# Pairwise products of 24 fields: six streamed fields, two more product pages, and the product pass in two halves

### What is the reference?

```python
pairs = np.array(list(itertools.combinations(range(F), 2)))
pi, pj = pairs[:, 0], pairs[:, 1]
p = jnp.einsum('bpe,pef->bpf', x[:, pi, :], W) * x[:, pj, :]
```

### What does the change do?

The number of streamed fields goes from 4 to 6, so at most 18 fields instead of 20 stay in pages, and five fields instead of three are loaded a second time. VectorE's pass over a pair is two instructions of 1024 columns, each with its own signal; TensorE waits for the half of the old product that it is about to overwrite. The slots for split W go from 3 to 5, and those for loaded chunks of W (four pairs each) from 4 to 3.

```diff
--- before.py
+++ after.py
@@ -6,12 +6,13 @@
 
 P = 128
 BLOCK = 512
+HALF = 1024
 PAGES = 24
-STREAMED = 4
+STREAMED = 6
 X_SLOTS = 5
 W_CHUNK = 4
-W_SLOTS = 4
-SPLIT_SLOTS = 3
+W_SLOTS = 3
+SPLIT_SLOTS = 5
 
 POOL_BLOCKS = (0, 1, 3)
 DVE_BLOCK = 2
@@ -102,7 +103,8 @@
     F, E, B = x.shape
     plan = Plan(F)
     PAIRS, ROWS = len(plan.pairs), len(plan.rows)
-    NB = B // BLOCK
+    NB, HALVES = B // BLOCK, B // HALF
+    PER_HALF = NB // HALVES
     CHUNKS = PAIRS // W_CHUNK
     assert E == P and PAIRS % W_CHUNK == 0
 
@@ -164,11 +166,11 @@
             for q in range(PAIRS):
                 k = plan.piece_page[q]
                 if q < PAIRS - 1:
-                    sp.wait_ge(piece_done, q + 1)
+                    sp.wait_ge(piece_done, HALVES * (q + 1))
                     sp.dma_start(out[q], page[k][:]).then_inc(page_sent[k], 16)
                 else:
                     for b in range(NB):
-                        sp.wait_ge(piece_done, q + 1 + b)
+                        sp.wait_ge(piece_done, HALVES * q + 1 + b)
                         sp.dma_start(out[q, :, cols(b)], page[k][:, cols(b)]).then_inc(tail_sent[b], 16)
             for k in range(PAGES):
                 n = plan.stores[k] - (k == plan.piece_page[-1])
@@ -217,10 +219,11 @@
                 r = plan.row_of[q]
                 hi, lo, prods = w_hi[q % SPLIT_SLOTS], w_lo[q % SPLIT_SLOTS], prod_ps[q % 2]
                 pe.wait_ge(w_split, q + 1)
-                if q >= 2:
-                    pe.wait_ge(piece_done, q - 1)
                 for b in range(NB):
                     g = NB * r + b
+                    if q >= 2 and b % PER_HALF == 0:
+
+                        pe.wait_ge(piece_done, HALVES * (q - 2) + b // PER_HALF + 1)
                     if q == plan.first[r]:
                         if b == DVE_BLOCK:
                             pe.wait_ge(x_split_dve, r + 1)
@@ -244,7 +247,7 @@
                     act.wait_ge(page_sent[k], 16 * plan.load_after[f, nth])
                 if plan.load_freed[f, nth]:
 
-                    act.wait_ge(piece_done, plan.load_freed[f, nth])
+                    act.wait_ge(piece_done, HALVES * plan.load_freed[f, nth])
                 act.dma_start(page[k][:], x[f]).then_inc(x_loaded[f], 16)
 
             def round_w(q):
@@ -316,10 +319,13 @@
                     dve.wait_ge(page_sent[k], 16 * plan.page_stores[q])
                 if plan.piece_after[q]:
 
-                    dve.wait_ge(piece_done, plan.piece_after[q])
+                    dve.wait_ge(piece_done, HALVES * plan.piece_after[q])
                 if q < PAIRS - 1:
-                    dve.wait_ge(prod_ready, NB * (q + 1))
-                    nc.vector.tensor_tensor(page[k][:], prod_ps[q % 2][:], src[:], ALU.mult).then_inc(piece_done, 1)
+                    for h in range(HALVES):
+                        half = slice(h * HALF, (h + 1) * HALF)
+                        dve.wait_ge(prod_ready, NB * q + PER_HALF * (h + 1))
+                        nc.vector.tensor_tensor(page[k][:, half], prod_ps[q % 2][:, half], src[:, half],
+                                                ALU.mult).then_inc(piece_done, 1)
                 else:
                     for b in range(NB):
                         dve.wait_ge(prod_ready, NB * q + b + 1)
```

### What did one profiled run look like?

How to read it: one execution, slowest core, us unless ns; L and a number is a source line. 1 busy time by engine, 2 the same in 40 slices (tenths; PEclk the granted TensorE clock), 3 DMA queues, 4 the chain that set the end, 5 groups by cost and what they waited for, 6 DMA issues and landing times.

```text
span 834.8 us, 8982 instructions
## 1 busy us (share of the span) xinstructions
PE 787.0 (94%) x3312; PEld 613.9 (74%) x3312; DVE 653.4 (78%) x304; ACT 143.8 (17%) x377; POOL 231.7 (28%) x355
## 2 busy tenths in 40 slices
PE   4999999999999999898998989989989989989896
PEld 3777777777777777676776767767767767767674
DVE  1898888888888887786878868868858868868687
ACT  3332222122122121111212102111102111121012
POOL 5553333233132231121313113113113122121114
PEclk8999999999999999999999999999989999999998
DMA  8999999999999999999999999999989999999999
GB/s 337 380 419 421 424 423 424 421 419 424 418 424 421 423 420 424 420 423 417 426 394 410 412 386 390 397 369 387 398 352 382 389 392 396 389 364 384 427 426 365
DMA packets 54474, 336.40 MB, mean 403 GB/s; under 512 B 6048, under 2 KB 6048, under 8 KB 15904
## 3 DMA queue, kind: packets, MB, share of 16 engines
q1 hardware_dynamic: 41904, 295.72, 86.3%
q10 hardware_dynamic: 12528, 40.11, 12.6%
HBM read 46.40 MB, written 289.41 MB: 402 GB/s over the span
## 4 chain that ended last, share of the span: by engine, by line
PE 76%; DMA 15%; DVE 7%; issue 1%; SPq 0%; POOL 0%; ACT 0%; DVEq 0%; ACTq 0%
PE prod_ps L229 26%; PE prod_ps L231 25%; PE prod_ps L230 25%; DMA out_dram<-page 13%; DVE page L322 7%; DMA page<-x_dram 1%; DVE page L326 0%; DVE x_lo L300 0%; SPq L155 0%; POOL x_lo L194 0%; ACT x_hi L269 0%; DVEq L109 0%; POOL w_lo L186 0%; SPq L149 0%; SPq L145 0%
## 5 line engine op out<-in xcount | busy, mean ns | idle before, releaser
L322 DVE TENSOR_TENSOR page<-prod_ps,page 128x2048 f32<-128x2048 f32 x275 | 629.8, 2290 | 161.5 <-PE prod_ps L231 120.0
L229 PE MATMUL prod_ps<-x_hi,w_hi 128*128 128x512 f32 x1104 | 446.7, 405 | 40.1 <-DVE page L322 24.5
L230 PE MATMUL prod_ps<-x_lo,w_hi 128*128 128x512 f32 x1104 | 435.7, 395 | 0.0
L231 PE MATMUL prod_ps<-x_hi,w_lo 128*128 128x512 f32 x1104 | 435.5, 394 | 0.0
L229 PEld LDWEIGHTS prod_ps<-x_hi,w_hi 128*128 128x128 f32 x1104 | 209.4, 190 | 130.2 <-issue 60.5
L186 POOL TENSOR_TENSOR w_lo<-w_sb,w_hi 128x128 fp32r<-128x128 f32 x276 | 127.0, 460 | 567.0 <-ACT w_hi L256 564.4
L231 PEld LDWEIGHTS prod_ps<-x_hi,w_lo 128*128 128x128 f32 x1104 | 209.9, 190 | 47.1
L230 PEld LDWEIGHTS prod_ps<-x_lo,w_hi 128*128 128x128 f32 x1104 | 210.5, 191 | 35.5
L256 ACT CAST w_hi<-w_sb 128x128 fp32r<-128x128 f32 x276 | 82.6, 299 | 654.8 <-PE prod_ps L231 653.0
L194 POOL TENSOR_TENSOR x_lo<-page,x_hi 128x512 fp32r<-128x512 f32 x75 | 105.6, 1409 | 27.0 <-ACT x_hi L269 24.3
L269 ACT CAST x_hi<-page 128x512 fp32r<-128x512 f32 x100 | 61.8, 621 | 25.0 <-PE prod_ps L231 12.3
## 6 DMA issues: line engine op xcount, KB each, us to landing
out_dram<-page SPq DMA_DIRECT2D x275, 1024.0 KB, 10.9
page<-x_dram ACTq DMA_DIRECT2D x22, 1024.0 KB, 10.1
w_sb<-w_dram ACTq DMA_DIRECT2D x65, 256.0 KB, 7.8
page<-x_dram SPq DMA_DIRECT2D x4, 1024.0 KB, 11.0
page<-x_dram SPq DMA_DIRECT2D x4, 256.0 KB, 4.1
w_sb<-w_dram SPq DMA_DIRECT2D x4, 256.0 KB, 14.1
out_dram<-page SPq DMA_DIRECT2D x4, 256.0 KB, 4.6
```

What stands on the lines that cost most here:

```text
L229: nc.tensor.matmul(prods[:, cols(b)], hi[:], x_hi[g % X_SLOTS][:], start=True, stop=False)
L230: nc.tensor.matmul(prods[:, cols(b)], hi[:], x_lo[g % X_SLOTS][:], start=False, stop=False)
L231: nc.tensor.matmul(prods[:, cols(b)], lo[:], x_hi[g % X_SLOTS][:], start=False, stop=True).then_inc(prod_ready, 1)
L322: nc.vector.tensor_tensor(page[k][:], prod_ps[q % 2][:], src[:], ALU.mult).then_inc(piece_done, 1)
```

### How long did it take before?

| | value |
|---|---|
| time, median of 3 runs | 832.81 us |
| the profiled execution's own time | 836.76 us |
| its span in the trace | 834.8 us |
| TensorE busy | 787.0 us (94%), 3312 matmuls |
| VectorE busy | 653.4 us (78%) |
| GpSimd, ScalarE busy | 231.7 us (28%), 143.8 us (17%) |
| DRAM read, written | 46.40 MB, 289.41 MB, 402 GB/s over the span |
| the chain that ended last | TensorE 76%, DMA 15%, VectorE 7% |

### Faster or slower?

About level: a run takes 0.33% less time than it did.

| | before | after |
|---|---|---|
| time, median of 20 runs | 832.72 us (830.66 to 837.85) | 831.03 us (829.01 to 832.88) |
| the profiled execution's own time | 836.76 us | 830.62 us |
| its span in the trace | 834.8 us | 828.8 us |
| TensorE, VectorE busy | 787.0, 653.4 us | 771.2, 678.3 us |
| the chain that ended last | TensorE 76%, DMA 15% | DMA 44%, TensorE 42% |

The ratio after to before is 0.9967, with a 95% interval of 0.9954 to 0.9981: about 2.7 us faster by the ratio, 1.7 us by the two medians. The two spans differ by 6.0 us because the profiled execution before lay 4 us above its median.

What follows compares the result with a forecast made beforehand. It took TensorE to set the pace first and DMA to bound the rest from about 318 us. Pages 10 us less, halves 2 to 3 us less, start a microsecond or two more: about 821 us, between 810 and 831.

Steps and rivals of the forecast that it cites:

- The start costs a microsecond or two: At the start, ScalarE needs the second chunk of W before rounding the second row's field, which may cost a microsecond or two.
- The two more pages bring 10 us, the two more loads taken off: In the late stage, six product pages lift DMA from 388 to 406 GB/s: 140 MB in 345 us instead of 355.
- The halves cost VectorE 134 ns a pair and, by shortening TensorE's 24.5 us of waits for VectorE, count for 2 to 3 us: VectorE's two halves cost 37 us in all against its 161.5 us of waiting; TensorE's slack gains 2 to 3 us.
- DMA bounds the late stage, and its rate falls for want of stores in flight: From about 318 us VectorE waits for pages; slices from 417 to 772 us average 388 GB/s, earlier ones 417 to 427.
- strongest way to the other side: Late rate not set by page number: 2.1 MB cost 5 us, start 2 us more, 840 us; slower by over 0.3%: 0.12.

### Why was the prediction right in direction and wrong in size?

The main cause of the measured outcome: the change holds two cures for one stage, which don't add up, and its new W buffers cost, at the start, several times what was forecast. In the late rows, where few pages take products, the halves alone made the kernel 12.7 us faster (822.81 us, ratio 0.9848; such differences go by the ratio to the kernel before, measured beside each), and the two more product pages alone 6.7 us (827.39 us, ratio 0.9919). Both together, without the new W buffers, took 824.73 us (ratio 0.9905, 7.9 us), which is no better than the halves alone. The whole change took 831.03 us, 2.7 us faster than before (0.9967), where 821 us, some 12 us faster, was forecast. So the W buffers took back 5.2 us.

- *The start costs a microsecond or two.* This is the step that failed most. The mechanism was named rightly: ScalarE rounds pair 4's W, from the second chunk, before the second row's field. Its size was not: ScalarE sat 9.94 us for the chunk, the first store was issued 5.0 us later, DMA moved 20.3 instead of 22.6 MB in the first 60 us, and a run limited by DMA for most of the rest didn't make that up. Putting the buffers back took the time to 824.73 us, 5.2 us less by the ratios and 6.3 by the medians; changing only the order of that first step took it to 825.17 us, 5.9 us less than the changed kernel by the medians. The new W buffers alone made the kernel before 3.5 us slower.
- *The two more pages bring 10 us, the two more loads taken off.* With nothing else changed they brought 6.7 us. The late rate came out above the forecast (409 instead of 406 GB/s); what lacked was the end, and a part of the 10 us may never have been there. Kernels with six product pages ended at 372 to 375 GB/s from 770 us on, those with four at 399 to 408. With six, the parts of the last store landed 4.9 to 7.0 us apart, with four and the four streamed fields of before 0.8 to 1.6 us, and the last 5 us of the changed kernel moved only 25 GB/s. That is some 4.6 us on no line of the forecast. And the 388 GB/s from which the 10 us were worked out came from an execution 4 us above the median; with the W buffers alone changed, the same rows ran at 392, by which the same sum gives 7 us, an estimate.
- *The halves cost VectorE 134 ns a pair and, by shortening TensorE's 24.5 us of waits for VectorE, count for 2 to 3 us.* The cost was right: two halves took 2 x 1217 ns against 2290, 144 ns more, and the kernel with halves alone was faster all the same. On top of the pages they brought 1.2 us, which the noise hides. Alone they brought 12.7 us (403 instead of 387 GB/s over 350 us are 5.6 MB, 13 us at 422 GB/s), and not through these waits: TensorE waited 23.5 us for VectorE with the halves alone, hardly less than 24.5. It was TensorE's time on a matmul that fell, from 238 to 231 ns between 420 and 770 us, with the hand-over between pairs shorter and the clock not at its lower level there. No run tells the two apart.
- *DMA bounds the late stage, and its rate falls for want of stores in flight.* Half right. The stage from 420 to 770 us went from 387 to 412 GB/s, and more pages alone brought 409. But with the halves and the old four pages it was 403, with TensorE's time on a matmul down: TensorE's pace held the rate back too, and the stage was not bound by DMA alone. That the two cures meet the same ceiling would explain why they overlap, but no run shows it: together they reached 412 GB/s, and where pages are plenty, from 60 to 420 us, the rate is 422 in both kernels.

So the forecast's strongest way to the other side, a late rate that stays, did not come about. Term by term, by the ratios: 6.7 us gained instead of 10, 1.2 instead of 2 to 3, and 5.2 us lost instead of 1 to 2, which makes the 2.7 us measured; each ratio is known to within some 1 to 3 us. Not tried: many stores in flight with a shorter end, why the parts drift apart, and the hand-over apart from the clock.

### What carries over to other kernels?

Where a pool of buffers runs short, look also at the engines beside the buffers: a consumer that frees its input in halves let the producer go on sooner, and alone did more than two more buffers alone (ratios 0.9848 and 0.9919), at no extra traffic. When DMA is the limit for most of a run, time in which it stands still at the start is hard to win back: one instruction put ahead in an in-order queue, whose data came late, held up the first store by 5.0 us and cost about as much of the total. Try the parts of a change alone: two cures for one stage didn't add up, but what they cost was paid in full. And take the rate that a forecast starts from out of more than one execution where they differ by as much as is forecast.

### What did the runs show of the hardware?

The 16 parts of a transfer don't land together when many transfers are queued. In the changed kernel the completions of one store spread by 2.5 us on average between 70 and 150 us, 8.7 us between 390 and 470 us, and 7.0 us at the last store. In the kernel before they spread by 8.0 us between 390 and 470 us too, and by 1.1 us between 550 and 770 us, where four pages take products. The changed kernel with 22 pages instead of 24 spread by 1.7 instead of 7.0 us there. It isn't always one part that lags: the last completion of the last store came 5.2 us behind the 15th in the changed kernel, and 0.7 us with its W buffers put back, where the 16 still spread by 6.6 us and the last stretch was as slow (375 GB/s). The Trainium skill says on its page "DMA: Bandwidth & Descriptors", in the section "Why a DMA increments its semaphore by 16 and not by 1", that a transfer runs on up to 16 engines that finish independently. The trace agrees, with 7.0 us between the first and the last completion of the last store.

Between 60 and 420 us DMA moved 422 GB/s between DRAM and SBUF in seven of the eight kernels (418 in the one with 22 pages), reads and writes together. The same page, in the section "Where 436 GB/s comes from", says that for transfers between DRAM and SBUF the DRAM side binds at about 358 GB/s for a core, and also that a transfer of 16 MB was measured at 425 GB/s. These runs, on one core of the chip, don't agree with the first and stand near the second.
